# Mask folded into the score matmul, turned scores from rows packed by DMA, in a conditioned attention and FFN block

## The chip, the cores and the metric

The kernel runs on one core of a Trainium2 chip. The metric is the device time of one execution in microseconds (us). The kernel before takes 434.54 us in the median of three runs (433.82 to 436.23). TensorE is the matmul engine (PE in the rows, PEld its weight load), VectorE is DVE, ScalarE is ACT, GpSimd is POOL and SyncE is SP; a q behind an engine's name stands for its queue of instructions.

## The reference

Eight sequences of 128 tokens with 512 channels pass through a conditioning matmul (one of 8 weights for each sequence), attention, a linear layer with LoRA and a gated FFN with quantised weights. Only the attention is touched:

```python
q = (hidden_states @ wq.T).reshape(b, s, N_HEADS, HEAD_DIM).transpose(0, 2, 1, 3)   # 32 heads of 16
k = (hidden_states @ wk.T).reshape(b, s, N_KV_HEADS, HEAD_DIM).transpose(0, 2, 1, 3) # 8 key heads
q = q * cos[None, None] + _rotate_half(q) * sin[None, None]
k = k * cos[None, None] + _rotate_half(k) * sin[None, None]
scores = jnp.einsum('bhqd,bhkd->bhqk', q, k) / math.sqrt(HEAD_DIM)
masked = jnp.where(causal[None, None], scores, NEG)
...
attn = jax.nn.softmax(final, axis=-1)
out = jnp.einsum('bhqk,bhkd->bhqd', attn, v)
```

With 128 tokens the chunk selection leaves every causal key allowed, so the attention is plain causal softmax attention.

## The kernel before

The eight sequences are worked off in two halves of four (index i, `HALVES`), so that one matmul has 4 x 128 = 512 token columns. In each half TensorE does the conditioning (L913), the projections of k, q and v (L892 to L894, three products of high and low parts), the attention, the output projection, the linear layer and the FFN. All tensors are channel-major: partitions hold channels, columns hold tokens. There is no scheduler; each engine's instructions stand in the order of the code, with semaphores between them.

The attention of a half goes sequence by sequence (b = 0 to 3). It has two passes over the scores.

- First pass, `scores(s)`: for 4 key heads and one query head per group, queries on the partitions and 4 x 128 keys as columns. A matmul with the identity writes the causal mask into the bank (L959), a second one adds the products (L960) of `qhh` (high part of the queries) and `khl` (keys, of which each of the four heads is kept in turn, other rows zero). VectorE takes the maximum (L727, `maxima`). After the eight matmuls of a sequence `turn_max(b)` (L967) turns the maxima on TensorE, and `store_shift(b)` (L736, VectorE) writes the negative maxima into rows 64 to 95 of the operand `qlm`; ScalarE copies them for the other heads (L459).
- Second pass, `scores_turned(s)`: keys on the partitions, 4 x 128 query columns, for each of the 8 key heads two matmuls: high parts (L986), then low parts and the shift (L987, 96 rows, from `ksel` and `qlm`). ScalarE takes the exponential (L486), GpSimd zeroes what is not causal (L619), and `values` (L1002, L1005) sums values and weights: four matmuls side by side for each line, in two steps c = 0 and 1 for each sequence. VectorE takes the reciprocal (L745), GpSimd and ScalarE normalise and split (L602, L471, L606).

The operands of both passes are made at the start of a half. VectorE and GpSimd rotate k and q (`rotate`); four DMAs of SP (L312) bring k twice into both halves of the partitions; ScalarE rounds (`k_hi`, `k_masked`, `q_hi`), VectorE takes the remainders (`k_lo`, `q_lo`, L719). Four GpSimd DMAs (L589) put a head selector into `ksel`, two more (L596) the masked keys. Behind its four DMAs SP then issues eight LoRA loads (L319, L321) and, in the first half, two weight loads (L339); after these it waits for the end of the attention.

The order on TensorE is a list `ORDER` (32 scores, with `turn_max(b)` put behind the second score of the next sequence). Before the first turned score 11 of its entries are issued; after turned score s all entries up to number 13 + s + 1 + s // 8 (`LEAD` is 13). `values(b - 1, c)` stands behind turned scores 0 and 2 of sequence b. `keep_warm` (L899) issues matmuls whose result is not used.

## Time and profile before

| | before |
|---|---|
| median of 3 runs | 434.54 us |
| span of the profiled execution | 431.7 us |
| TensorE busy | 389.4 us (90%) |
| VectorE busy | 257.3 us (60%) |
| ScalarE busy | 184.9 us (43%) |
| GpSimd busy | 146.7 us (34%) |
| mean granted TensorE clock | 0.986 |

The span goes from the first to the last instruction of one execution taken by the profiler; for that execution no other time is given, and what lies around the span is read as the median minus the span, 2.8 us. A busy share is a mean over all stages. The granted clock is 1.0 at 2.4 GHz and 0.5 at 1.2 GHz. A time in brackets behind a row of the timeline is how long the engine sat idle before it, and what released it.

### The profile page before, as it was taken

How to read it: one execution, taken by the hardware profiler on the slowest of the kernel's cores; microseconds unless marked ns; L12 is line 12 of the kernel's file. 1: busy time of each engine (PE TensorE's matmuls, PEld its weight loads, DVE VectorE, ACT ScalarE, POOL GpSimd, SP SyncE). 2: the span in 40 equal slices, each digit the busy share in tenths (PEclk: the TensorE clock that was granted, in tenths of full speed). 3: DMA queues.
4: the chain of work that ended last, by engine and by line, in shares of the span. 5: the costliest groups of instructions: out<-in, count | busy, mean ns of one | idle time of the engine just before them, and what ended most of it. 6: DMA issues, size and time to landing. Idle time of an engine off the chain costs nothing.

```text
span 431.7 us, 5287 instructions
## 1 busy us (share of the span) xinstructions
PE 389.4 (90%) x1927; PEld 274.9 (64%) x1927; DVE 257.3 (60%) x375; ACT 184.9 (43%) x314; POOL 146.7 (34%) x159
## 2 busy tenths in 40 slices
PE   0989687999989999999998996899999999999894
PEld 0988334443468788887888852543347878888682
DVE  0056677475654658998241588747653256999525
ACT  1041773456363347665001086445634036667210
POOL 1008622357773002334020181335768100333400
PEclk9999988999999999999999999899999999999999
DMA  7933640000221733346068142000052023343002
GB/s 249 396 117 62 157 117 0 2 0 1 99 84 50 272 118 113 131 148 219 2 192 247 34 112 49 2 0 2 1 197 97 2 97 120 125 144 102 23 0 98
DMA packets 18907, 42.94 MB, mean 99 GB/s; under 512 B 2242, under 2 KB 9922, under 8 KB 17218
## 3 DMA queue, kind: packets, MB, share of 16 engines
q1 hardware_dynamic: 15474, 39.11, 26.6%
q0 software_dynamic: 2496, 3.15, 3.9%
q10 hardware_dynamic: 912, 0.35, 0.3%
q8 instruction: 15, 0.25, 0.2%
q14 instruction: 10, 0.08, 0.1%
HBM read 36.31 MB, written 2.10 MB: 89 GB/s over the span
## 4 chain that ended last, share of the span: by engine, by line
PE 69%; DVE 9%; ACT 7%; DMA 5%; issue 4%; POOL 3%; SPq 1%; ACTq 1%; DVEq 0%; POOLq 0%
PE bank L1098 9%; PE bank L1099 9%; PE bank L913 6%; PE bank L959 4%; PE bank L986 4%; PE bank L960 3%; PE bank L892 3%; PE bank L1128 3%; PE bank L1129 3%; PE bank L893 3%; PE bank L894 3%; PE bank L1002 3%; PE bank L987 3%; PE bank L1005 2%; PE bank L1103 2%
## 5 line engine op out<-in xcount | busy, mean ns | idle before, releaser
L1098 PE MATMUL bank<-arena,wf 128*128 128x512 f32 x176 | 68.8, 391 | 0.0
L1099 PE MATMUL bank<-arena,wf 128*128 128x512 f32 x176 | 68.5, 389 | 0.0
L619 POOL TENSOR_SCALAR_AFFINE_SELECT slots<-slots 128x512 f32<-128x512 f32 x64 | 39.9, 633 | 60.3 <-ACT slots L486 60.2
L727 DVE TENSOR_REDUCE mx<-bank 128x4 f32<-128x512 f32 x64 | 42.7, 681 | 25.3 <-PE bank L960 25.0
L486 ACT ACTIVATE slots<-bank 128x512 f32<-128x512 f32 x64 | 37.4, 596 | 28.4 <-PE bank L987 15.4
L517 ACT ACTIVATE wf<-stage 128x512 fp32r<-128x512 int32 x32 | 20.1, 634 | 58.4 <-PE bank L1103 40.8
L960 PE MATMUL bank<-arena 128*128 128x512 f32 x64 | 39.0, 629 | 0.0
L639 POOL TENSOR_TENSOR xc<-slots,xc 128x512 fp32r<-128x512 f32 x8 | 11.1, 1382 | 78.8 <-ACT xc L534 78.8
L745 DVE RECIPROCAL nrm<-bank 128x128 f32<-128x128 f32 x32 | 28.7, 929 | 15.2 <-PE bank L1005 15.0
L1098 PEld LDWEIGHTS bank<-arena,wf 128*128 128x128 f32 x176 | 33.0, 188 | 7.2
L1099 PEld LDWEIGHTS bank<-arena,wf 128*128 128x128 f32 x176 | 33.0, 188 | 7.1
L986 PE MATMUL bank<-arena 128*128 128x512 f32 x64 | 29.4, 460 | 7.2 <-DVE qlm L736 5.5
L959 PE MATMUL bank<-maskq,eyeb 128*128 128x512 bf16 x64 | 26.8, 419 | 8.8 <-ACT arena L433 4.2
L849 DVE SCALAR_TENSOR_TENSOR slots<-slots 128x512 f32<-128x512 f32 x22 | 32.8, 1493 | 0.8
L639 POOL TENSOR_TENSOR arena<-slots,arena 128x512 fp32r<-128x512 f32 x14 | 20.0, 1432 | 29.8 <-ACT arena L534 29.8
L838 DVE TENSOR_SCALAR wf<-stage 128x512 fp32r<-128x512 int32 x34 | 17.3, 516 | 21.0 <-PE bank L1129 13.6
L986 PEld LDWEIGHTS bank<-arena 128*128 128x128 f32 x64 | 12.5, 195 | 26.2 <-issue 18.0
L899 PE MATMUL bank<-maskq,eyeb 128*128 128x512 bf16 x71 | 19.1, 402 | 11.0 <-DVE headsel L651 11.0
L1128 PE MATMUL bank<-arena,wf 128*128 128x512 f32 x56 | 22.2, 397 | 2.8 <-DVE wf L838 2.8
L959 PEld LDWEIGHTS bank<-maskq,eyeb 128*128 128x128 bf16 x64 | 6.6, 103 | 28.3 <-issue 21.2
L1129 PE MATMUL bank<-arena,wf 128*128 128x512 f32 x56 | 21.8, 390 | 0.0
L444 ACT ACTIVATE arena<-slots 64x512 fp32r<-64x512 f32 x32 | 20.1, 627 | 0.7
(144 smaller groups left out, 850.1 us busy)
## 6 DMA issues: line engine op xcount, KB each, us to landing
stage<-in_gu_q_dram SPq DMA_DIRECT2D x22, 512.0 KB, 3.7
stage<-in_dn_q_dram SPq DMA_DIRECT2D x10, 512.0 KB, 3.3
stage<-in_cond_w_dram SPq DMA_DIRECT2D x4, 1024.0 KB, 8.4
raw<-in_cond_w_dram SPq DMA_DIRECT2D x4, 1024.0 KB, 8.6
xres<-in_xT_dram SPq DMA_DIRECT2D x8, 256.0 KB, 4.2
arena<-arena POOLq DMA_DIRECT2D x4, 512.0 KB, 4.6
stage<-in_c_w_dram SPq DMA_DIRECT2D x2, 1024.0 KB, 5.0
out_dram<-slots SPq DMA_DIRECT2D x8, 256.0 KB, 5.3
```

Of the source, the lines that this page charges most:

```text
L486: nc.scalar.activation(slots[:, n, :], bank[ST_BANK[n % 2]][:, :], ACT.Exp, scale=QK_SCALE).then_inc(s_exp, 1)
L619: nc.gpsimd.affine_select(out=p, in_=p, compare_op=ALU.is_ge, fill=0.0, base=0, pattern=[[0, GROUPS], [1, S]], channel_multiplier=-1).then ...
L639: nc.gpsimd.tensor_tensor(hid(n, 1), slots[:, U_SLOT[n % 4], :], f(hid(n, 0)), ALU.subtract).then_inc(s_hlo, 1)
L727: nc.vector.tensor_reduce(mx[:, b % 2, 4 * t:4 * t + 4, j], bank[at][:, :].rearrange("p (g k) -> p g k", g=4), AX_X, ALU.max).then_inc(s_m ...
L849: nc.vector.scalar_tensor_tensor(out=u, in0=th, scalar=0.5, in1=u, op0=ALU.mult, op1=ALU.mult).then_inc(s_h, 1)
L959: mm(ps[:, :], eyeb[:, :], maskq[:, :], start=True, stop=False)
L960: mm(ps[:, :], qhh[:, t, j, S * b:S * b + S], khl[:, 4 * t:4 * t + 4, S * b:S * b + S], start=False, stop=True).then_inc(s_S, 1)
L986: mm(ps[:, :], khl[:, g, tokens], qhh[:, g // 4, :, tokens], start=True, stop=False)
L1098: mm(ps[w][:, :], wt[:, w, k, :], xb[:, 0, k, :], start=(k == 0), stop=False)
L1099: mm(ps[w][:, :], wt[:, w, k, :], xb[:, 1, k, :], start=False, stop=(k == KB - 1))
L1128: mm(bank[4 + o][:, :], wt, hid(n, 0), start=(n == 0), stop=False)
L1129: last = mm(bank[4 + o][:, :], wt, hid(n, 1), start=False, stop=(n == I_TILES - 1))
```

## The change

The mask matmul of the first pass is gone: the operands `sq` and `sk` hold 64 rows of queries or keys and, in the other 64 rows, rows of a table whose products are the mask. GpSimd copies these table rows into both operands by four DMAs for each half. ScalarE fills a table of four copies at the start, and makes half as many copies of the queries.

The second pass has one matmul of 49 rows for each key head. Rows 64 r to 64 r + 48 of `k4` and `q4` hold the high part, the low part and again the high part of the keys against high, high and low part of the queries (16 rows each), and one row of ones against the negative maxima. To bring the 16 channels of a head together, SP issues 30 DMAs from SBUF to SBUF for each half: 6 for k and 6 for each of the four query groups, each from 64 partitions x 512 numbers into 16 partitions x 4 x 512 numbers. The negative maxima go into the row by two more DMAs of SP for each sequence (`load_shift`). The first turned score of a half waits for all 30 (`s_pack`), the first of each sequence for its maxima rows (`s_srow`). The weights of k and q and the rotation tables are permuted on the host to fit.

```diff
+        with nc.sbuf_tensor("sk0", [P, GROUPS, T], F32R) as sk0:
...
-        qhh = arena[:, 0:4096].rearrange("p (t j n) -> p t j n", t=2, j=GROUPS)
+        sq = arena[:, 0:4096].rearrange("p (t j n) -> p t j n", t=2, j=GROUPS)
         x1 = arena[:, 0:4096].rearrange("p (a k n) -> p a k n", a=2, k=KB)
-        khl = arena[:, 4096:8192].rearrange("p (g n) -> p g n", g=NKV)
-        ksel = arena[:, 8192:12288].rearrange("p (g n) -> p g n", g=NKV)
+        q4 = arena[:, 4096:12288].rearrange("p (m j n) -> p m j n", m=PAIRS, j=GROUPS)
...
+        def packed(tile, r, c):
+            return f(tile[64 * r + HD * c:64 * r + HD * c + HD])
...
+                sp.wait_ge(s_khi, i + 1)
+                for r in range(2):
+                    for c in (0, 2):
+                        sp.dma_start(packed(k4, r, c), f(khi[64 * r:64 * r + 64, :])).then_inc(s_pack, 16)
+                sp.wait_ge(s_klo, i + 1)
+                for r in range(2):
+                    sp.dma_start(packed(k4, r, 1), slots[64 * r:64 * r + 64, 2, :]).then_inc(s_pack, 16)
+                for j in range(GROUPS):
+                    sp.wait_ge(s_qhi, i * 8 + 2 * j + 2)
                     for r in range(2):
-                        sp.dma_start(kdup[t][64 * r:64 * r + 64, :],
-                                     slots[64 * t:64 * t + 64, 2, :]).then_inc(s_kdup[t], 16)
+                        for c in (0, 1):
+                            sp.dma_start(packed(q4[:, :, j, :], r, c),
+                                         f(sq[64 * r:64 * r + 64, r, j, :])).then_inc(s_pack, 16)
+                    sp.wait_ge(s_qlo, i * 8 + 2 * j + 2)
+                    for r in range(2):
+                        sp.dma_start(packed(q4[:, :, j, :], r, 2), slots[64 * r:64 * r + 64, 4 + j, :]).then_inc(s_pack, 16)
...
+                def load_shift(b):
+                    sp.wait_ge(s_shift, i * NB + b + 1)
+                    for r in range(2):
+                        row = 64 * r + 3 * HD
+                        sp.dma_start(f(q4[row:row + 1, :, :, S * b:S * b + S]),
+                                     f(shift[4 * GROUPS * r:4 * GROUPS * r + 4 * GROUPS, b % 2, :])
+                                     ).then_inc(s_srow[b % 2], 16)
...
-                def k_hi(t):
-                    act.wait_ge(s_kdup[t], 32 * (i + 1))
-                    nc.scalar.activation(khi[64:128, t, :], kdup[t][64:128, :], ACT.Copy).then_inc(s_khi, 1)
+                def k_hi():
+                    act.wait_ge(s_krope, i + 1)
+                    nc.scalar.activation(khi[:, :], slots[:, 2, :], ACT.Copy).then_inc(s_khi, 1)
                 def k_masked(t):
-                    act.wait_ge(s_klo, i * 2 + t + 1)
+                    act.wait_ge(s_khi, i + 1)
                     for g in range(4):
-                        nc.scalar.activation(khl[:, 4 * t + g, :], kdup[t], ACT.Copy,
-                                             scale=keyrow[:, g:g + 1]).then_inc(s_km, 1)
+                        nc.scalar.activation(sk[t][64 * t:64 * t + 64, g, :], f(khi[64 * t:64 * t + 64, :]), ACT.Copy,
+                                             scale=keyrow[64 * t:64 * t + 64, g:g + 1]).then_inc(s_km, 1)
                 def q_hi(j):
...
                         act.wait_ge(s_projlo, KB)
                     for t in range(2):
-                        for r in (t, 1 - t):
-                            nc.scalar.activation(qhh[64 * r:64 * r + 64, t, j, :], slots[64 * t:64 * t + 64, 4 + j, :],
-                                                 ACT.Copy).then_inc(s_qhi, 1)
-                k_hi(0)
-                k_hi(1)
+                        nc.scalar.activation(sq[64 * t:64 * t + 64, t, j, :], slots[64 * t:64 * t + 64, 4 + j, :],
+                                             ACT.Copy).then_inc(s_qhi, 1)
+                k_hi()
...
-                def copy_shift(b):
-                    act.wait_ge(s_shift, i * NB + b + 1)
-                    nc.scalar.activation(qlm[1][64:64 + NH, :, S * b:S * b + S],
-                                         f(qlm[0][64:64 + NH, :, S * b:S * b + S]), ACT.Copy).then_inc(s_shift2, 1)
...
-                for b in range(NB):
-                    pool.dma_start(ksel[64:64 + NH, :, S * b:S * b + S], headsel[:, :, :]).then_inc(s_sel, 16)
+                else:
+                    pool.wait_ge(s_projlo, KB)
+                for t in range(2):
+                    other = slice(64 - 64 * t, 128 - 64 * t)
+                    for dst, src in ((sq[other, t, :, :], maskqr), (sk[t][other, :, :], maskkr)):
+                        pool.dma_start(dst, src[other, :].rearrange("p (o n) -> p o n", o=1).broadcast_to(
+                            [64, GROUPS, T])).then_inc(s_mrows, 16)
...
-                def k_lo(t):
-                    dve.wait_ge(s_khi, i * 2 + t + 1)
-                    nc.vector.tensor_tensor(kdup[t][64:128, :], kdup[t][64:128, :], f(khi[64:128, t, :]),
+                def k_lo():
+                    dve.wait_ge(s_khi, i + 1)
+                    nc.vector.tensor_tensor(slots[:, 2, :].bitcast(F32R), slots[:, 2, :], f(khi[:, :]),
                                             ALU.subtract).then_inc(s_klo, 1)
                 def q_lo(j):
-                    dve.wait_ge(s_qhi, i * 16 + 4 * j + 3)
+                    dve.wait_ge(s_qhi, i * 8 + 2 * j + 2)
                     for t in range(2):
-                        nc.vector.tensor_tensor(qlm[t][0:64, j, :], slots[64 * t:64 * t + 64, 4 + j, :],
-                                                f(qhh[64 * t:64 * t + 64, t, j, :]), ALU.subtract).then_inc(s_qlo, 1)
+                        x = slots[64 * t:64 * t + 64, 4 + j, :]
+                        nc.vector.tensor_tensor(x.bitcast(F32R), x, f(sq[64 * t:64 * t + 64, t, j, :]),
+                                                ALU.subtract).then_inc(s_qlo, 1)
...
-                    mt = bank[at][0:NH, 0:S].rearrange("h (o q) -> h o q", o=1).broadcast_to([NH, GROUPS, S])
-                    sel = headcol[:, :].rearrange("h (j o) -> h j o", o=1).broadcast_to([NH, GROUPS, S])
-                    nc.vector.tensor_tensor(qlm[0][64:64 + NH, :, S * b:S * b + S], mt, sel,
+                    if b > 1:
+                        dve.wait_ge(s_srow[b % 2], 32 * (2 * i + b // 2))
+                    elif i:
+                        dve.wait_ge(s_srow[b % 2], 32 * 2 * i)
+                    nc.vector.tensor_scalar(shift[:, b % 2, :], bank[at][0:NH, 0:S], -1.0, None,
...
-            pe.wait_ge(s_init, 3)
+                    mm(bank[k][:, :], eyeb[:, :], eyeb[:, :].rearrange("p (o n) -> p o n", o=1).broadcast_to([P, NB, S]),
+                       start=True, stop=True)
+            pe.wait_ge(s_init, 2)
...
+                        pe.wait_ge(s_mrows, (i + 1) * 64)
                         pe.wait_ge(s_km, i * 8 + 4 * t + 4)
-                        pe.wait_ge(s_qhi, i * 16 + 4 * j + 2 * t + 2)
+                        pe.wait_ge(s_qhi, i * 8 + 2 * j + t + 1)
                     bank_read(n)
-                    mm(ps[:, :], eyeb[:, :], maskq[:, :], start=True, stop=False)
-                    mm(ps[:, :], qhh[:, t, j, S * b:S * b + S], khl[:, 4 * t:4 * t + 4, S * b:S * b + S],
-                       start=False, stop=True).then_inc(s_S, 1)
+                    mm(ps[:, :], sq[:, t, j, S * b:S * b + S], sk[t][:, :, S * b:S * b + S],
+                       start=True, stop=True).then_inc(s_S, 1)
...
-                        pe.wait_ge(s_ksel[g // 4], i * 16 + 16)
-                        pe.wait_ge(s_sel, (i + 1) * 16 * NB)
-                        pe.wait_ge(s_qlo, i * 8 + 8)
+                        pe.wait_ge(s_pack, (i + 1) * 16 * 6 * ROT)
                     if s % 8 == 0:
-                        pe.wait_ge(s_shift, i * NB + b + 1)
-                    if g // 4 and ST_ORDER.index(4) == s % 8:
-                        pe.wait_ge(s_shift2, i * NB + b + 1)
+                        pe.wait_ge(s_srow[b % 2], 32 * (2 * i + b // 2 + 1))
                     if s >= 2:
                         pe.wait_ge(s_exp, i * 32 + s - 1)
                     tokens = slice(S * b, S * b + S)
-                    mm(ps[:, :], khl[:, g, tokens], qhh[:, g // 4, :, tokens], start=True, stop=False)
-                    mm(ps[:, :], ksel[0:64 + NH, g, tokens], qlm[g // 4][0:64 + NH, :, tokens],
-                       start=False, stop=True).then_inc(s_ST, 1)
+                    rows = slice(64 * (g // 4), 64 * (g // 4) + 3 * HD + 1)
+                    mm(ps[:, :], k4[rows, g % 4, tokens], q4[rows, g % 4, :, tokens],
+                       start=True, stop=True).then_inc(s_ST, 1)
...
+    turn = np.arange(HD).reshape(2, 2, HD // 4).transpose(1, 0, 2).reshape(HD)
+    def spread(w):
+        return w.reshape(2, 4, HD, H)[:, :, turn].transpose(0, 2, 1, 3).reshape(P, H)
...
```

SyncE, half 0, from its transfers of the keys on: before, four copies of k, then the eight LoRA loads (the names are target and source of a transfer, with the target's shape).

```order
L312 DMA slots<-slots 64x512 x2
L312 DMA nrm<-slots 64x512 x2
L318 TENSOR_LOAD ids_sb
L318 ISA x2
L319 ISA
L319 DMA loraA<-in_c_A_dram 128x128
```

The same place now; the last four rows stand behind the eight LoRA loads and the two weight loads.

```order
L295 DMA k<-khi 16x4x512 x4
L298 DMA k<-slots 16x4x512 x2
L303 DMA arena<-arena 16x4x512 x4
L307 DMA arena<-slots 16x4x512 x2
```

What was 4 transfers ahead of the LoRA loads is 30 (the last two rows stand four times), and the maxima rows come behind those loads, in the same queue.

TensorE around `turn_max(1)` (L967), which stands between turned scores 6 and 7: before, with two matmuls for a score of either pass.

```order
L959 MATMUL bank4<-maskq,eyeb 128x512
L960 MATMUL bank4<-arena 128x512
L986 MATMUL bank6<-arena 128x512
L987 MATMUL bank6<-wf,arena 128x512
L967 MATMUL bank5<-eyef,mx 32x128
L986 MATMUL bank7<-arena 128x512
L987 MATMUL bank7<-wf,arena 128x512
L959 MATMUL bank3<-maskq,eyeb 128x512
L960 MATMUL bank3<-arena 128x512
L986 MATMUL bank6<-arena 128x512
```

The same place now.

```order
L960 MATMUL bank4<-wf,arena 128x512
L983 MATMUL bank6<-arena,k4 128x512
L967 MATMUL bank5<-eyef,mx 32x128
L983 MATMUL bank7<-arena,k4 128x512
L960 MATMUL bank3<-sk0,arena 128x512
L983 MATMUL bank6<-arena,k4 128x512
```

The order of the scores is the same; between the turned maxima and the first turned score of the next sequence (the last row) four matmuls have become two.

## Rows read from the trace of the kernel before

**Rows 1.** Timeline, TensorE: start and length (us), line, operands, count, idle before.

```profile
67.39 0.47 PE L986 MATMUL bank<-arena 128*128 128x512 f32 x1 [2.75 <-DVE qlm L736]
...
77.27 0.50 PE L986 MATMUL bank<-arena 128*128 128x512 f32 x1
...
89.20 0.50 PE L986 MATMUL bank<-arena 128*128 128x512 f32 x1
...
100.65 0.47 PE L986 MATMUL bank<-arena 128*128 128x512 f32 x1
...
112.86 1.04 PE L1005 MATMUL bank<-slots,ones 128*32 128x512 f32 x8
...
271.27 0.47 PE L986 MATMUL bank<-arena 128*128 128x512 f32 x1 [2.75 <-DVE qlm L736]
```

**Rows 2.** Timeline, TensorE, one step of sequence 0: two turned, two score matmuls, the next.

```profile
72.79 0.40 PE L986 MATMUL bank<-arena 128*128 128x512 f32 x1
...
73.73 0.40 PE L986 MATMUL bank<-arena 128*128 128x512 f32 x1
...
78.86 1.06 PE L1002 MATMUL bank<-slots,vpad 128*32 128x512 f32 x8
...
80.71 0.50 PE L986 MATMUL bank<-arena 128*128 128x512 f32 x1
```

**Rows 3.** Groups of instructions: busy us, mean ns of one, idle before them.

```profile
L727 DVE TENSOR_REDUCE mx<-bank 128x4 f32<-128x512 f32 x64 | 42.7, 681 | 25.3 <-PE bank L960 25.0
L619 POOL TENSOR_SCALAR_AFFINE_SELECT slots<-slots 128x512 f32<-128x512 f32 x64 | 39.9, 633 | 60.3 <-ACT slots L486 60.2
L486 ACT ACTIVATE slots<-bank 128x512 f32<-128x512 f32 x64 | 37.4, 596 | 28.4 <-PE bank L987 15.4 <-PE bank L1005 12.8
```

**Rows 4.** Timeline, SyncE, start of half 1: starts, issue times.

```profile
245.30 1.16 SPq L312 DMA_DIRECT2D slots<-slots  x2
246.51 1.25 SPq L312 DMA_DIRECT2D nrm<-slots  x2
248.53 0.37 SPq L319 DMA_DIRECT2D loraA<-in_c_A_dram  x1
...
253.72 0.37 SPq L321 DMA_DIRECT2D loraB<-in_c_B_dram  x1
```

**Rows 5.** Stretches: length, busy of each engine (count), granted clock, DMA share, GB/s.

```profile
42.00:43.00 1.00, 1.00 (x6) 0.84 (x5) 0.04 (x1) 0.00 (x0) 0.92 (x2) 1.00 1.18 206
...
54.00:55.00 1.00, 0.67 (x2) 0.32 (x2) 0.22 (x1) 1.00 (x3) 0.92 (x2) 0.63 0.94 363
...
68.00:69.00 1.00, 1.00 (x5) 0.48 (x4) 0.03 (x1) 0.60 (x1) 0.15 (x1) 0.50 0.00 0
...
70.00:71.00 1.00, 1.00 (x4) 0.71 (x3) 0.82 (x2) 0.00 (x0) 0.00 (x0) 0.50 0.00 0
...
247.00:248.00 1.00, 1.00 (x6) 0.83 (x5) 0.74 (x2) 0.00 (x0) 0.92 (x2) 1.00 0.92 209
```

**Rows 6.** DMA issues: transfer, queue, count, KB each, median us to landing.

```profile
arena<-arena POOLq DMA_DIRECT2D x4, 512.0 KB, 4.6
...
arena<-headsel POOLq DMA_DIRECT2D x8, 128.0 KB, 7.1
...
slots<-slots SPq DMA_DIRECT2D x4, 128.0 KB, 3.0
...
loraA<-in_c_A_dram SPq DMA_DIRECT2D x8, 64.0 KB, 1.8
```

**Rows 7.** Timeline, VectorE: maxima two in a row; `store_shift`.

```profile
65.25 1.28 DVE L727 TENSOR_REDUCE mx<-bank 128x4 f32<-128x512 f32 x2
66.56 0.68 DVE L736 TENSOR_TENSOR qlm<-bank,headcol 32x512 fp32r<-32x512 f32 x1
```

**Rows 8.** Timeline, GpSimd, sequence 3, half 0.

```profile
104.61 1.28 POOL L602 TENSOR_TENSOR nrm<-pv,nrm 128x512 f32<-128x512 f32 x1
...
108.94 2.98 POOL L619 TENSOR_SCALAR_AFFINE_SELECT slots<-slots 128x512 f32<-128x512 f32 x5
```

94 lines of the change are left out of this document (45 added, 49 removed).

## The prediction

> **What bounds the kernel now.** I read the page first: TensorE is busy for 90% of the span at a mean clock of 0.986, the others 34 to 60%. Then the timeline of TensorE through the attention of half 0. Its marks are the first turned score of each sequence: 67.39, 77.27, 89.20 and 100.65, (271.27 is the first of half 1), and the end of the last `values` at 112.86 + 1.04 = 113.90 [rows 1]. So the four sequences take 9.9, 11.9, 11.5 and 13.2 us, 46.5 together. One step of sequence 0 (two turned, two score matmuls) takes 73.73 - 72.79 = 0.94 us, thus 0.235 for a matmul of 512 columns at full clock, and one `values` step 80.71 - 78.86 = 1.85 us [rows 2]. Eight steps and two of `values` are 11.2 us: TensorE bounds sequences 1 and 2. The maxima (64 of 681 ns), exponentials (596 ns) and selects (633 ns) [rows 3] fit beside it. In sequence 3 the chain is another: GpSimd's normalisation at 104.61, and after it the last five selects to 111.9 [rows 8], with `values` behind. The start of the stage is bound elsewhere too: TensorE sits idle for 2.75 us in both halves until `store_shift` is done [rows 1, 7].
>
> **What the change takes away.** 64 mask matmuls and 64 second turned matmuls, 128 x 0.235 = 30 us of TensorE at full clock. That time comes back only while nothing else is late, so I go through each sequence (T is its first turned score).
>
> Sequence 0: `turn_max(1)` stands behind turned score 6, and eight maxima go ahead of it. VectorE does two in 1.28 us with a little overlap [rows 7], so 0.6 each: 0.6 + 8 x 0.6 = 5.4, and 0.3 to 0.4 for the smaller `store_shift`: T + 5.7. Today the next turned score starts at once. Now the row must be carried by two DMAs of SP. Issue took 0.37 us (LoRA) to 0.6 us (L312) each [rows 4], landing 1.8 us for the smallest transfers [rows 6], 3.0 for L312's. Two issues and a landing make 2.5 to 4.2 us; I take 3.1. Sequence 0 then lasts 8.8 us. Sequence 1: 7 turned and 7 scores (3.3), two `values` (3.7), some 0.7 of waiting for ScalarE, 0.7 for turn and `store_shift`, 3.1 for the row: 11.5. Sequence 2: VectorE also has four reciprocals, `turn_max(3)` comes at 6.7, the row lands at 10.1. Sequence 3 keeps its GpSimd chain, whose links are not touched: 12.8. Sum 43.2, a gain of 3.3 us for each half of the 15 that TensorE is freed of. What is queued behind the waiting turned score is everything on TensorE, the next scores and `values` too, and all other engines wait for those.
>
> These waits have a second price. After the 2.75 us of idling the granted clock is 0.50 at 68 and still at 70 us [rows 5], about 3.5 us at 1.2 GHz in which a matmul takes twice as long. The new waits of sequences 0 to 1 and 1 to 2 are about 3 us long, so near the same. If each brings a slow stretch, the four sequences come to about 47.4, a loss of 0.9. I take the middle, a gain of 1.2 us for each half, and keep 3.3 (5.1 with the shortest landing) and -0.9 as ends.
>
> **What it adds: the packing.** Each half gets 30 transfers of 128 KB by SP, and the first turned score waits for all of them. The issue alone is 0.6 us (1.16 for two [rows 4]), 18 us. The question is how long each occupies the DMA engines. L312 lands on 64 partitions, the head selector on 32; while both run (42 to 43 us) or L312 alone (247 to 248) the engines are full (0.92 to 1.18) and move only 206 to 209 GB/s, where loads to 128 partitions reach 363 at a share of 0.94 [rows 5]. So the receiving side limits. At 209 GB/s a transfer of 131,072 bytes takes 0.63 us: the lower bound, as if 16 partitions took what 32 do. The upper bound: the most that a row shows going into one partition is 206 / 32 = 6.4 GB/s, and 16 of them take 103 GB/s, 1.27 us. The new transfers land on 16 partitions. No row shows that; I take 1.27, because the engines are already full at half of the rate and no row shows a partition that takes more. 30 x 1.27 = 38 us for each half; at the lower bound 19.
>
> The Trainium skill ("SBUF — State Buffer", section on door 1, the DMA port swizzle) says that the rate depends on how many of 16 ports the partitions reach, with 196 GB/s measured for partitions 0 to 63 but 104 for 0 to 15. The first agrees with the 209 of rows 5; no run shows the second. An estimate by it is 131,072 / 104 = 1.26 us, 37.8 for 30, and the total of my forecast; by the rate of L312's row alone it would be that of the first rival.
>
> Half 1: L312 starts at 245.30 [rows 4]; now a copy of 0.6 stands ahead, the first transfer runs from about 246.5, the 30th ends at 284.5. Behind them in the same queue come the eight LoRA loads (5.6 us of issue [rows 4], mostly hidden while the packs drain; 0.5 MB, 2.0 us) and only then the maxima rows, 1.8: 288.3 against 271.27 [rows 1], +17.0. The maxima themselves are no longer late: ScalarE loses the wait for L312 and half of its copies, so `store_shift` comes some 4 us sooner than now, which is worth nothing.
>
> Half 0: GpSimd first issues four mask transfers of 512 KB (64 partitions, 2.1 MB: 10 us at 209 GB/s; a single one took 4.6 [rows 6]) at 38 to 41 us, on the same engines. The packs start at 41. 39 + 10 + 38 = 87 if they simply add, 79 if the masks hide wholly; I take 84. Then the LoRA loads 2.0, the two weight loads that stand ahead of the maxima rows (960 KB at the 363 GB/s of rows 5, 2.7) and 1.8: 90.5 against 67.39, +23.1. In half 1 they are issued when the conditioning is done and run under the projections.
>
> Start of the kernel: the first TensorE instruction no longer waits for the head selector, but the first weights bound it: -0.3. The mask copies on ScalarE (1.2 us at 10 us) and a fill on GpSimd (2 us at 2 us) lie in idle time. Behind the attention nothing changes; all that follows waits for its end, so a delay goes through one to one.
>
> **Sum.** 17.0 + 23.1 - 2 x 1.2 - 0.3 = +37.4. 431.7 + 37.4 = 469.1; with the 2.8 us around the span, 471.9. The median of the runs shown, 434.54, is the profiled execution plus these 2.8.
>
> **Rivals.**
> 1. Transfers into 16 partitions cost what L312's did, 0.63 us. Then half 1 is bound by SP's issue and by `q_lo`, which waits on VectorE behind maxima: 30 issues take 18 us, some 4 more go in waits for `q_lo` (an estimate from the pace of the maxima), so the last pack is issued at 268, the LoRA loads by 273.9, rows at 277.0: +5.8. Half 0: 39 + 10 + 19 = 68, + 2.0 + 2.7 + 1.8 + 0.6 for the row's own issue = 75.1: +7.7. Total 431.7 + 13.5 - 2.4 - 0.3 + 2.8 = 445.3. For it: between 64 and 32 partitions no loss is seen. Against: from 128 to 64 there is.
> 2. Faster: packs into different groups of 16 partitions overlap each other, issues take 0.37 us as for LoRA, rows land after 2.4. Place: the first turned score of each half. It would come 3.6 and 4.0 us later, and each half would win back 5.1: 7.6 - 10.2 - 0.3 = -2.9, thus 431.6. It decides from a delay under 5.1 us for each half. Against it: eight LoRA loads (5.6 us of issue) always stand between the last pack and the first row.
> 3. In between, with two groups of partitions overlapping in part, 0.9 to 1.1 us a transfer: 455 to 465.
>
> A chance of no difference remains if 1 and 2 mix.
>
> **Chances.** Forecast 0.50 (472, itself 462 to 485: masks fully added +3, waits at the low clock +4, LoRA issue not hidden +5). Rival 1 0.26 (439 to 452, with the 3.3 or -0.9 for each half). Rival 3 0.14. Faster 0.05. Within 0.5% (2.2 us, about what a measurement of this kernel tells from no change) 0.05. Slower 0.90. The range 441 to 484 leaves out the two small cases and the tails of the forecast.
>
> **What would show it.** Right: the packs' landing times grow along a half, since a queue builds up; DMA share near 1 at 100 GB/s for over 30 us from 246 us on; TensorE idle over 10 us ahead of the first turned score of each half; idle of 2.5 to 3.5 us ahead of that of sequences 1 and 2, released by the maxima rows. Wrong: about 200 GB/s in that stretch (rival 1), idle under 3 us there (rival 2), or a first turned score that waits for the maxima rows' LoRA loads and not for packs. The forecast falls if a pack takes 0.9 us or less.

## The result, and the profile after

The changed kernel takes 476.8 us in the median against 434.5 before: ratio 1.102, 95% interval 1.094 to 1.111. The forecast was 472, in a range of 441 to 484. The sign and nearly the size are right, but two terms of the sum were far off and cancelled each other. Most of what follows is about them. Times of single stages come from one profiled execution of each kernel, which can lie off the median of its kernel: by +3.5 us for the changed kernel, -4.4 without the maxima row, +3.7 with 128 rows and no row, +5.7 with the mask matmul back, +4.8 for the kernel before without its mask, and by about 2 us at most for the others.

The timeline of TensorE in the changed kernel (start and length in us, line, operands, shape, count, idle before it and what ended it), at the same marks as [rows 1]:

```profile
79.23 0.76 PE L983 MATMUL bank<-arena,k 49*128 49x512 f32 x1 [16.86 <-DMA arena<-shift]
...
92.64 0.79 PE L983 MATMUL bank<-arena,k 49*128 49x512 f32 x1 [1.34 <-DMA arena<-shift]
...
107.24 0.78 PE L983 MATMUL bank<-arena,k 49*128 49x512 f32 x1 [1.92 <-DMA arena<-shift]
...
124.70 0.79 PE L983 MATMUL bank<-arena,k 49*128 49x512 f32 x1 [0.58 <-DMA arena<-shift]
...
141.41 1.05 PE L1001 MATMUL bank<-slots,ones 128*32 128x512 f32 x8
...
307.73 0.76 PE L983 MATMUL bank<-arena,k 49*128 49x512 f32 x1 [13.69 <-DMA arena<-shift]
...
363.96 1.07 PE L1001 MATMUL bank<-slots,ones 128*32 128x512 f32 x8
```

Put beside [rows 1], the profiled executions (span 478.6 against 431.7, +46.9) part as follows. The ends of the sequences are 141.41 + 1.05 = 142.46 and 363.96 + 1.07 = 365.03; those of before are 113.90 and, read the same way, 317.76.

| stretch | before | after | difference | forecast |
|---|---|---|---|---|
| start to first turned score, half 0 | 67.4 | 79.2 | +11.8 | +22.8 |
| four sequences, half 0 | 46.5 | 63.2 | +16.7 | -1.2 |
| to the first turned score of half 1 | 157.4 | 165.3 | +7.9 | +17.0 |
| four sequences, half 1 | 46.5 | 57.3 | +10.8 | -1.2 |
| behind them | 113.9 | 113.6 | -0.4 | 0 |

The stretches ahead of the first turned scores, which hold the packs, the LoRA and weight loads and the first maxima row, grew by 19.7 us instead of 39.8. The sequences, forecast to win 2.4, lost 27.5. The page of the changed kernel says where to look:

```profile
span 478.6 us, 5066 instructions
...
PE 402.1 (84%) x1799; PEld 270.2 (56%) x1799; DVE 251.7 (53%) x371; ACT 169.9 (36%) x290; POOL 147.9 (31%) x156
...
PEclk9999865595579899999999998558888999999998
...
L983 PE MATMUL bank<-arena,k 49*128 49x512 f32 x64 | 39.2, 639 | 42.6 <-DMA arena<-shift 37.7
...
L983 PEld LDWEIGHTS bank<-arena,k 49*128 49x128 f32 x64 | 14.4, 232 | 74.3 <-issue 53.9
```

TensorE runs 128 matmuls fewer (1799 against 1927 on the page of before), and yet is busy for 402.1 us instead of 389.4. The clock row falls to 5 in both attention stages; in before's it never falls under 8 (mean 0.880 against 0.986). A 49-row matmul has a mean of 639 ns, and ahead of its weight loads the loader stood idle for 53.9 us with "issue" as the reason, that is for nothing the profile names. One step at full clock shows it. First TensorE's matmuls, then its weight loads, changed kernel; in the loads' rows the bracket is the idle time of the loader before each:

```profile
98.03 0.50 PE L960 MATMUL bank<-wf,arena 128*128 128x512 f32 x1
98.45 0.50 PE L983 MATMUL bank<-arena,k 49*128 49x512 f32 x1
98.88 0.50 PE L960 MATMUL bank<-sk,arena 128*128 128x512 f32 x1
...
98.03 0.19 PEld L960 LDWEIGHTS bank<-wf,arena 128*128 128x128 f32 x1 [0.25 <-issue]
98.45 0.18 PEld L983 LDWEIGHTS bank<-arena,k 49*128 49x128 f32 x1 [0.24 <-ACT slots L490]
98.88 0.19 PEld L960 LDWEIGHTS bank<-sk,arena 128*128 128x128 f32 x1 [0.25 <-issue]
```

The loads of the kernel before, in the step of [rows 2]:

```profile
72.56 0.19 PEld L986 LDWEIGHTS bank<-arena 128*128 128x128 f32 x1
72.79 0.19 PEld L987 LDWEIGHTS bank<-wf,arena 96*128 96x128 f32 x1
...
73.27 0.20 PEld L960 LDWEIGHTS bank<-arena 128*128 128x128 f32 x1
73.50 0.19 PEld L986 LDWEIGHTS bank<-arena 128*128 128x128 f32 x1
73.73 0.19 PEld L987 LDWEIGHTS bank<-qlm,arena 96*128 96x128 f32 x1
```

Before, the loads of L960, L986 and L987 follow at 0.23 us, the pace of the matmuls, with no pause: each runs beside the matmul ahead. (The only pause in a step, 0.28 us, stands ahead of the mask's load, left out here, whose 0.10 us are then made up.) Now one load comes every 0.43 us and the loader stands still for 0.24 to 0.25 us in between, the length of one matmul. Load and matmul take turns: 0.235 + 0.19 = 0.43 us instead of 0.235, and two of them take 0.85 us, nearly what four took. At the lower clock, 0.50 in all of 80 to 96 us, it is worse:

```profile
82.22 0.79 PE L960 MATMUL bank<-wf,arena 128*128 128x512 f32 x1
82.95 0.79 PE L983 MATMUL bank<-arena,k 49*128 49x512 f32 x1
83.67 0.79 PE L960 MATMUL bank<-sk,arena 128*128 128x512 f32 x1
...
80.00:96.00 16.00, 14.66 (x28) 5.75 (x32) 7.62 (x12) 4.78 (x8) 5.10 (x8) 0.50 0.00 1
```

Here it is 0.72 us a matmul. The last row is a stretch as in [rows 5]: TensorE counts as busy for 14.66 of 16 us, the clock is 0.50 throughout. Before, the clock was back at 1.00 from 72 us on, under 5 us after its single idle time; here it comes back at 97.0.

The packs, read from SyncE's timeline of half 0 and two stretches of half 1 in the changed kernel:

```profile
50.78 2.79 SPq L303 DMA_DIRECT2D arena<-arena  x4
53.61 1.25 SPq L307 DMA_DIRECT2D arena<-slots  x2
...
67.70 0.36 SPq L313 DMA_DIRECT2D loraA<-in_c_A_dram  x1
...
74.92 1.24 SPq L322 DMA_DIRECT2D arena<-shift  x2
...
290.00:294.00 4.00, 2.86 (x13) 1.41 (x11) 3.91 (x7) 0.00 (x0) 0.00 (x0) 1.00 1.08 176
298.00:302.00 4.00, 0.00 (x0) 0.00 (x0) 0.00 (x0) 0.00 (x0) 0.00 (x0) 0.50 1.09 181
```

SyncE issues a pack of q in 0.62 to 0.72 us; the six of k, issued while the mask rows' transfers ran, stand at 39.6 to 50.7 us. In half 1 the DMA engines are full (shares 1.08 and 1.09) and move 176 to 181 GB/s, so a pack of 131,072 bytes takes 0.72 to 0.74 us of them, not 1.27. In half 0 they are not even full, and 201 GB/s is near what the issue lets through (131,072 bytes / 0.63 us = 208):

```profile
64.00:68.00 4.00, 0.00 (x0) 0.00 (x0) 1.56 (x5) 0.00 (x0) 0.00 (x0) 0.50 0.83 201
68.00:72.00 4.00, 0.00 (x0) 0.00 (x0) 0.00 (x0) 0.00 (x0) 0.00 (x0) 0.50 0.32 80
```

The last pack of half 0 is issued at 66.8 us and landed by about 70 (the median from issue to landing is 3.9 us). LoRA loads, two weight loads and then the first maxima row follow it in the queue, the row at 74.92.

### The profile page after: what moved, and what is told of

It is laid out like the page before. It is cut to its first block, busy times and chain, and to the rows that moved or that the text cites. A ratio compares the mean times of both kernels' runs of the same rounds, so it can differ in the third digit from the quotient of the medians.

```text
span 478.6 us, 5066 instructions
## 1 busy us (share of the span) xinstructions
PE 402.1 (84%) x1799; PEld 270.2 (56%) x1799; DVE 251.7 (53%) x371; ACT 169.9 (36%) x290; POOL 147.9 (31%) x156
## 4 chain that ended last, share of the span: by engine, by line
PE 61%; SPq 11%; DVE 7%; DMA 6%; POOL 5%; issue 5%; ACT 3%; ACTq 1%; DVEq 0%; POOLq 0%
PE bank L1095 8%; PE bank L1094 8%; PE bank L983 5%; PE bank L998 4%; PE bank L960 4%; PE bank L913 4%; PE bank L1001 4%; SPq L303 4%; PE bank L891 3%; PE bank L1124 3%; PE bank L893 3%; PE bank L1125 3%; PE bank L892 3%; DMA arena<-shift 3%; DMA stage<-in_cond_w_dram 2%
## 5 line engine op out<-in xcount | busy, mean ns | idle before, releaser
L983 PE MATMUL bank<-arena,k 49*128 49x512 f32 x64 | 39.2, 639 | 42.6 <-DMA arena<-shift 37.7
L983 PEld LDWEIGHTS bank<-arena,k 49*128 49x128 f32 x64 | 14.4, 232 | 74.3 <-issue 53.9
L898 PE MATMUL bank<-eyeb 128*128 128x512 bf16 x71 | 19.1, 402 | 11.1 <-DVE eyeb L650 11.1
L837 DVE TENSOR_SCALAR wf<-stage 128x512 fp32r<-128x512 int32 x34 | 17.3, 517 | 20.5 <-PE bank L1125 13.6
L998 PE MATMUL bank<-slots,vpad 128*32 128x512 f32 x128 | 25.8, 889 | 0.0
L960 PE MATMUL bank<-sk,arena 128*128 128x512 f32 x32 | 20.6, 645 | 4.7 <-DMA wf<-maskkr 4.7
L1001 PE MATMUL bank<-slots,ones 128*32 128x512 f32 x128 | 24.0, 828 | 0.0
L960 PE MATMUL bank<-wf,arena 128*128 128x512 f32 x32 | 19.6, 613 | 3.6 <-DVE mx L725 3.6
```

The costliest lines, as they stand in the source:

```text
L960: mm(ps[:, :], sq[:, t, j, S * b:S * b + S], sk[t][:, :, S * b:S * b + S], start=True, stop=True).then_inc(s_S, 1)
L983: mm(ps[:, :], k4[rows, g % 4, tokens], q4[rows, g % 4, :, tokens], start=True, stop=True).then_inc(s_ST, 1)
L998: mm(bank[0][32 * m:32 * m + 32, :], vpad[:, b, 2 * m + c, :], slots[:, 4 * c + m, :], start=(c == 0), stop=(c == 1), tile_position=(0, 32 ...
L1001: last = mm(bank[1 + b % 2][32 * m:32 * m + 32, :], ones2[:, c, :], slots[:, 4 * c + m, :], start=(c == 0), stop=(c == 1), tile_position=( ...
```

## The experiments

Two theories stood against each other. A: the sequences lose because a 49-row matmul beside 128-row ones exposes the weight loads. B: they lose because each waits for its row by DMA. With both goes a question about the clock. All changes were made to the changed kernel but for the two named "before". Times of profiled executions are told by the marks of the table above. The ratios are to the kernel before as it was run beside each (medians 431.5 to 434.0 us).

One thing differs from execution to execution without an edit to it: the rate at which the DMA engines move the packs. In half 0 it is 195 to 217 GB/s in the changed kernel, in the first experiment below and in "both together", but 135 to 149 without the maxima row and 127 to 134 with the first row ahead of the LoRA loads. In half 1 it is 172 to 183 in the changed kernel and 167 to 176 without the row, but 130 to 142 in the first experiment, in "both together" and with the row ahead. A pack thus costs between 0.63 us (the issue) and about 1.0 us, and two stretches ahead of a first turned score that no edit tells apart can differ by 3 us (168.4 in the first experiment, 165.3 in the changed kernel). What sets the rate is open.

**Turned scores over 128 rows.** The products are no longer the packed scores; everything else stays.

```diff
-mm(ps[:, :], k4[rows, g % 4, tokens], q4[rows, g % 4, :, tokens],
+mm(ps[:, :], k4[:, g % 4, tokens], sq[:, g // 4, :, tokens],
```

> The changed kernel, but each turned score is a matmul over 128 rows (k4 against sq instead of 49 rows of k4 against q4); the turned scores hold other numbers. Packs, maxima rows and all waits stay. Theory A (what was added in the sequences is the weight load, which shows next to a 49-row matmul: 0.43 us from matmul to matmul at full clock instead of 0.235): the interval falls to 0.235, the first turned scores stay at 79 and 308 us, the four sequences shrink from 63 and 57 us to about 47 each, total 448 to 455 us. Rival B (the waits for the maxima rows hold the clock at 1.2 GHz, the load is a side effect): intervals of 0.45 in long stretches at clock 0.5, total 465 to 475 us.

456.5 us, 1.054 (1.048 to 1.061) of before: 20 us faster than the changed kernel and just above the 448 to 455 that were expected. The sequences take 47.1 and 47.3 us instead of 63.2 and 57.3; the first turned scores stand at 80.14 and 295.65. The same two matmuls in its timeline, at full clock, are 0.34 us apart, further on in a run of them 0.24 (95.68 and 95.92), and the second weight load starts 0.11 us behind the first:

```profile
92.82 0.50 PE L983 MATMUL bank<-arena,k 128*128 128x512 f32 x1
93.16 0.40 PE L960 MATMUL bank<-sk,arena 128*128 128x512 f32 x1
...
92.82 0.19 PEld L983 LDWEIGHTS bank<-arena,k 128*128 128x128 f32 x1 [0.55 <-ACT slots L490]
92.93 0.19 PEld L960 LDWEIGHTS bank<-sk,arena 128*128 128x128 f32 x1
```

More than twice the rows are multiplied, and it is faster: 26 of the 27.5 us that the sequences lost come back. Not all of that is the exposed load itself, as the clock comes back sooner too, though TensorE sat idle for 17.54 us ahead of this first turned score (16.86 in the changed kernel). The stretch, a view of TensorE alone:

```profile
84.00:88.00 4.00, 2.94 (x10) 0.95 0.00 1
```

The clock is at 1.00 from 84.2 on here, 4.1 us after the first turned score, and from 97.0 in the changed kernel, 17.8 us after it; in half 1 it is 3.8 and 18.0 us. Theory A does not say why the sequences only came back to 47 with a third of the work gone. (The 168.4 us to half 1's first turned score, against 165.3, come with packs at 131 to 141 GB/s.)

**No maxima row.** The row's transfers are dropped, the matmul has 48 rows, and the shift is not applied; the first turned score of a sequence waits for `store_shift` alone.

```diff
-for b in range(NB):
-    load_shift(b)
...
-pe.wait_ge(s_srow[b % 2], 32 * (2 * i + b // 2 + 1))
+pe.wait_ge(s_shift, i * NB + b + 1)
...
-rows = slice(64 * (g // 4), 64 * (g // 4) + 3 * HD + 1)
+rows = slice(64 * (g // 4), 64 * (g // 4) + 3 * HD)
```

> The changed kernel without the row of maxima: no transfer of it, 48 rows in the turned matmul, the first turned score of a sequence waits for the maxima on VectorE as before; the softmax is left unshifted. Theory A: first turned score at about 70 us (end of the packs) instead of 79, in half 1 some 6 us sooner, the waits of 1.3 to 1.9 us ahead of sequences 1 and 2 go, intervals of 0.43 us stay: total 448 to 456 us. Rival B: with the waits the low clock goes too, sequences of 46 us, total 435 to 445 us.

455.2 us, 1.056 (1.049 to 1.062). First turned scores 73.13 and 286.81, sequences 54.2 and 48.7. So the row costs too: 9.0 and 8.6 us in the sequences, 6.1 and 5.8 ahead of them (165.3 - 159.5). The 73.13, for which 70 was expected, and with it the 6.1, hold the slow packs of this execution; with packs at 207 GB/s the next experiment has 70.45. The idle times ahead of the three later sequences were only 1.34, 1.92 and 0.58 us in half 0, 3.8 together. The rest of the 9.0 came with them without being a wait; the mean clock is 0.917 against 0.880. Behind the first turned score, though, the clock comes back as late as with the row, after 17.9 and 15.9 us.

**Both together.**

```diff
+mm(ps[:, :], k4[:, g % 4, tokens], sq[:, g // 4, :, tokens],
...
+pe.wait_ge(s_shift, i * NB + b + 1)
```

> The changed kernel with the turned matmul over all 128 rows (k4 against sq: its products are no longer the packed scores) and without the maxima row and its transfers (the shift isn't applied): both edits tried before, together. Theory: with the 49-row matmul gone the four sequences took 47.1 and 47.3 us although a third of TensorE's work had left; what kept them there is the wait of each sequence's first turned score for its row. If so, they take 43 to 44 us here (what the kernel before takes without its mask matmul: 43.5), the first turned score of half 0 stands near 73 and the run is near 446 us (456.5 less 3.5 a half, less some 3 before the first turned score). Rival: the row's wait was hidden and the vector engine holds the sequences at 47: then only the 3 us before the first turned score go, 453 us.

429.3 us, 0.990 (0.985 to 0.995): 1% under the kernel before, and far under the 446 that was expected. Sequences 42.3 and 40.1 us, first turned scores 70.45 and 277.63. The theory that the row kept the first experiment at 47 holds, but it priced the row too low: 43 to 44 was expected in the sequences, and ahead of them 9.7 and 3.5 us went, where 3 were expected in all. The rates of the packs are alike in these two executions, so these are the better prices for the row ahead of the sequences. The four kernels form a square:

| sequences, half 0 / half 1 | row by DMA | no row |
|---|---|---|
| 49 (48) rows | 63.2 / 57.3 | 54.2 / 48.7 |
| 128 rows | 47.1 / 47.3 | 42.3 / 40.1 |

The narrow matmul costs 8.6 to 16.1 us a half, the row 4.8 to 9.0. Both are dearest in each other's company, where the mean clock is lowest too (0.880, against 0.917, 0.933 and 0.945).

**Before, with one narrow matmul.** The kernel before, its second turned matmul over 49 rows instead of 96 (part of the low products and of the shift is left out). No pack, no row, no new wait.

```diff
-mm(ps[:, :], ksel[0:64 + NH, g, tokens], qlm[g // 4][0:64 + NH, :, tokens],
+mm(ps[:, :], ksel[0:3 * HD + 1, g, tokens], qlm[g // 4][0:3 * HD + 1, :, tokens],
```

> The kernel before, with the second turned matmul over 49 rows instead of 96 (the shift and part of the low products are left out). Nothing else differs, no transfer, no wait. Theory A (a matmul of 49 rows next to one of 128 rows shows the weight load both ways): 64 x 2 x 0.19 = 24 us more on TensorE, of which 10 to 20 lie on the path: total 445 to 455 us. Rival B (row count is indifferent): same time within 0.5%.

451.0 us, 1.046 (1.034 to 1.059). Sequences 55.9 and 54.7 instead of 46.5: half as many rows, 17.6 us more. Its weight loads show where:

```profile
84.08 0.18 PEld L987 LDWEIGHTS bank<-qlm,arena 49*128 49x128 f32 x1 [0.24 <-issue]
84.50 0.10 PEld L959 LDWEIGHTS bank<-maskq,eyeb 128*128 128x128 bf16 x1 [0.24 <-issue]
84.51 0.20 PEld L960 LDWEIGHTS bank<-arena 128*128 128x128 f32 x1
84.73 0.19 PEld L986 LDWEIGHTS bank<-arena 128*128 128x128 f32 x1
```

A pause of 0.24 us stands ahead of the narrow load, which has none at 96 rows (72.79 above); the wide loads of L960 and L986 have none either. This step is the first behind `values`. Further on a step, from one turned score's first matmul to the next (74.31, 75.52, 76.72), takes 1.21 us instead of the 0.94 of [rows 2]: the narrow matmul starts 0.32 us behind the one ahead of it instead of 0.23, and the one behind it follows after 0.43 instead of 0.24. These 0.27 us, 64 times, are 17.3 of the 17.6. The mean clock stays at 0.970, and the clock is back at 1.00 by 6.2 and 5.0 us after the first turned scores (3.9 and 4.9 in the kernel before), so this is nearly the price of the exposed loads alone.

**Packs that land on 64 partitions.** Without the row as above, and each pack's destination spread over 64 partitions instead of 16, matmuls over 64 rows (the products change).

```diff
-sp.dma_start(packed(k4, r, c), f(khi[64 * r:64 * r + 64, :]))
+sp.dma_start(f(k4[64 * r:64 * r + 64, c, :]), f(khi[64 * r:64 * r + 64, :]))
...
+rows = slice(64 * (g // 4), 64 * (g // 4) + 64)
```

> As the kernel without the row of maxima, but each of the 30 packs lands on 64 partitions x 512 instead of 16 x 4 x 512 (64 rows in the turned matmul, other numbers). If landing on 16 partitions is what slows the packs (1.27 us as forecast, or 0.73 by the 180 GB/s seen in half 1), the first turned score comes sooner than without the row alone: by 15 us at 1.27, by at most 3 us at 0.73; the total follows. If issue (0.63 us each) is the limit, nothing changes (under 1 us).

441.5 us, 1.021 (1.013 to 1.029), against 455.2 with 16 partitions. First turned score 67.87 instead of 73.13, more than the 3 us that 0.73 a pack would allow; 157.3 instead of 159.5 us between the halves. (The profiled executions differ by 9.3 us: half 0's sequences took 4.7 us less as well and half 1's 2.8 more, for which I have no cause. The medians differ by 13.7, since the profiled execution without the row lies 4.4 under its median.) The pages' DMA rows, first with 64 partitions, then with 16 (KB each, median us to landing), and stretches of packs, again 64 first:

```profile
arena<-arena SPq DMA_DIRECT2D x32, 128.0 KB, 2.3
...
60.00:64.00 4.00, 0.00 (x0) 0.00 (x0) 2.86 (x7) 0.00 (x0) 0.00 (x0) 0.65 0.89 205
```

```profile
arena<-arena SPq DMA_DIRECT2D x32, 128.0 KB, 4.1
...
278.00:282.00 4.00, 0.00 (x0) 0.00 (x0) 2.41 (x6) 0.00 (x0) 0.00 (x0) 0.60 1.08 170
...
68.00:72.00 4.00, 0.00 (x0) 0.00 (x0) 0.00 (x0) 0.00 (x0) 0.00 (x0) 0.50 1.12 141
```

205 GB/s at a share of 0.89 is all that SyncE's issue lets through, in both halves (199 to 205); with 16 partitions the engines are the limit in this execution, at 170 in half 1 and 141 in half 0. So landing on 16 partitions does cost, a fifth to a third here and next to nothing in the changed kernel's half 0 (201 at 0.83), but in no run a half. In the timeline a 64-row matmul beside a 128-row one is also 0.43 us from the next at full clock (90.11, 90.54, 90.96): so 64 rows still count as narrow and 96 no longer do; nothing between them was run. The clock comes back late here too, after 17.2 and 18.6 us.

**The first row ahead of the LoRA loads.**

```diff
+load_shift(0)
...
-for b in range(NB):
+for b in range(1, NB):
     load_shift(b)
```

> The changed kernel with the maxima rows of sequence 0 issued ahead of the LoRA loads and the two weight loads instead of behind them. If the queue of SyncE delays the first turned score, it comes 8 to 9 us sooner in half 0 (70.5) and 6 us in half 1, total 458 to 464 us. Rival: the LoRA loads now delay the rows of sequence 1, and half of it is given back, 465 to 470; if the packs are the limit, no gain.

471.6 us, 1.090 (1.082 to 1.099): 5 us better, less than was expected, most of it in half 0's sequences (58.6 instead of 63.2). The first turned scores miss the expectation: half 0's comes only 2.9 us sooner (76.37, for 70.5), and half 1's stretch is 167.2, even longer. SyncE does issue the row 6.2 us earlier, but it lands late:

```profile
68.74 1.24 SPq L313 DMA_DIRECT2D arena<-shift  x2
...
76.37 0.76 PE L985 MATMUL bank<-arena,k 49*128 49x512 f32 x1 [13.37 <-DMA arena<-shift]
```

6.4 us pass from the second issue's end to the matmul, where the changed kernel needed 79.23 - 76.16 = 3.1. In this execution the packs issued before still drain: the engines are full (share 1.09 to 1.10) at 127 to 134 GB/s from 64 to 74 us, and in half 1 at 131 to 142 from 276 to 300. In the changed kernel they moved 201 and were down to a share of 0.32 from 68 us on, so there nothing but the queue (LoRA loads, weight loads, row) stood between about 70 us and 79.23. The slow packs took up what the new order had freed. Rate and order can't be parted in this run, and what the order would win with packs at 201 GB/s isn't shown.

**No packs of q.** 128 rows as in the first experiment, and the 24 q packs of each half are not issued (the matmul doesn't read them).

```diff
-for c in (0, 1):
-    sp.dma_start(packed(q4[:, :, j, :], r, c), f(sq[64 * r:64 * r + 64, r, j, :])).then_inc(s_pack, 16)
...
-for r in range(2):
-    sp.dma_start(packed(q4[:, :, j, :], r, 2), slots[64 * r:64 * r + 64, 4 + j, :]).then_inc(s_pack, 16)
```

> The changed kernel with the turned matmul over 128 rows (as the first experiment of this study) and without the 24 packs of q in each half (q4 keeps old data; the matmul doesn't read it); the 6 packs of k, the mask rows and the maxima row's transfer stay. It prices the 24 packs before the first turned score. Theory (a pack costs 0.63 us of SyncE's issue and 0.73 to 0.75 us of full DMA engines, and the packs set the first turned score): the first turned score of half 0 moves from 80.1 back to what the row and the score chain allow, 68 to 71 us, and the stretch from the end of half 0's sequences to half 1's first turned score from 168.4 (this kernel's in its first form) to 158 to 161 us; run 437 to 442 us. Rival 1 (the six k packs and the mask rows, which share the queues' time, hold it instead): half 0's first turned score stays above 75 us and the run above 447 us. Rival 2 (each pack really takes 1.27 us, and part of it had been hidden behind the score chain): the same gain as the theory, but the k packs, which stay, then take over 5 us to land even without the q packs behind them.

448.6 us, 1.039 (1.031 to 1.047), against 456.5 with them. Half 0's first turned score moves from 80.14 to 75.08, half 1's stretch from 168.4 to 159.8. The stretch of half 1 is what the theory expected (158 to 161); half 0 is not, and the total fell on the first rival's side, though not for its reason. SyncE's timeline:

```profile
63.73 0.37 SPq L307 DMA_DIRECT2D loraA<-in_c_A_dram  x1
...
70.24 0.42 SPq L337 DMA_DIRECT2D stage<-in_dB_dram  x1
70.72 11.47 SPq L316 DMA_DIRECT2D arena<-shift  x3
```

With no packs of q to send it still stands in its waits for the `q_lo`, issues the LoRA loads from 63.73 on and the weight loads to 70.66, and only then the row. So 24 packs are worth 5.1 us ahead of half 0's first turned score; behind them the queue's order shows. In half 1 they are worth 8.6 us at 131 to 141 GB/s, and 5.5 against the changed kernel's 165.3, whose packs ran at 172 to 183. (Its half 1 sequences took 52.4 us instead of 47.3, with stretches at a clock of 0.66; I have no cause for that.)

**Idle matmuls ahead of the first turned score.**

```diff
 issued = FIRST
+keep_warm(36, 0)
```

> The changed kernel with 36 idle bf16 matmuls (8.5 us at full clock) in each half just ahead of the first turned score, in the 13.7 to 16.9 us for which TensorE stands idle there. Theory 1 (the clock is at its lower level after T0 because TensorE stood idle before it): the sequences fall from 63.2 and 57.3 us to what the one 49-row matmul alone made of them in the kernel before, 55 to 56 us, and the run is 7 to 10 us shorter, near 468. Theory 2 (the lower clock comes from the sequences' own pauses and the short alternation, whatever came before): the run is the same within 2 us, with the low stretch merely moved. If the warm-up overran the wait, the first turned score would stand later than 79.2 and 307.7.

479.6 us against 476.8 (1.114, interval 1.104 to 1.124, of before): no gain. The sequences moved to 59.4 and 59.9 us, 3.8 less in half 0 and 2.6 more in half 1, and half 0's first turned score still had 8.94 us of idle ahead of it, since the idle matmuls ended before the row was there. The clock was held at 1.00 until 75.9 us, yet it is 0.50 again from 76 to 96. Theory 2 is nearer. With 8.9 and 6.7 us of idle left, this run alone doesn't test a TensorE that is busy without a break up to that point; but in the first experiment the clock came back within 4.1 us after 17.54 us of idle, so idle time ahead of the sequences doesn't suffice to keep the clock down in them.

**The mask matmul back.** A wide bf16 matmul ahead of each score matmul into the same bank, overwritten by it.

```diff
+mm(ps[:, :], eyeb[:, :], eyeb[:, :].rearrange("p (o n) -> p o n", o=1).broadcast_to([P, NB, S]), start=True, stop=True)
 mm(ps[:, :], sq[:, t, j, S * b:S * b + S], sk[t][:, :, S * b:S * b + S],
```

> The changed kernel with one more 128-row bf16 matmul ahead of each of the 64 score matmuls, into the same bank and overwritten by it: the TensorE work of the mask matmul that the fold removed, 64 matmuls of 0.235 us = 15.0 us at full clock. Theory (TensorE bounds the sequences through the exposed weight loads): the fold's saving is real and comes off a bound engine, so putting the work back adds most of it, of which about 50 scores of 64 lie in the sequences: +8 to +15 us, 485 to 494 us. Rival (the waits and the clock bound the sequences, and the extra work keeps the clock up): within 3 us of the changed kernel, 474 to 480 us.

474.0 us (469.4 to 479.7; 1.095, interval 1.083 to 1.106, of before), against 476.8. The theory expected 8 to 15 us more; the rival, 474 to 480, is nearer. The timeline shows how little 64 matmuls cost:

```profile
100.35 0.50 PE L985 MATMUL bank<-arena,k 49*128 49x512 f32 x1
100.78 0.39 PE L960 MATMUL bank<-eyeb 128*128 128x512 bf16 x1
100.82 0.58 PE L962 MATMUL bank<-wf,arena 128*128 128x512 f32 x1
101.33 0.50 PE L985 MATMUL bank<-arena,k 49*128 49x512 f32 x1
```

A step is 0.98 us with three matmuls, 0.85 with two: the third costs 0.13. A higher clock goes with it: its mean is 0.90 to 0.93 over the runs instead of 0.88 to 0.89. The clock comes back 20.2 us after the first turned score in half 0 and 4.8 us after it in half 1. In this kernel, what the fold took off TensorE bought nothing that these runs show.

**Before, without the mask.** The kernel before, no mask matmul: the maxima are taken over all keys. They only shift the exponent, and GpSimd's selects (L619) still mask the weights.

```diff
-mm(ps[:, :], eyeb[:, :], maskq[:, :], start=True, stop=False)
 mm(ps[:, :], qhh[:, t, j, S * b:S * b + S], khl[:, 4 * t:4 * t + 4, S * b:S * b + S],
-   start=False, stop=True).then_inc(s_S, 1)
+   start=True, stop=True).then_inc(s_S, 1)
```

> The kernel before without the mask matmul of the first pass: the maxima go over all keys instead of the causal ones, which shifts the exponent by more but leaves the softmax the same. It is what folding the mask can bring at most. 64 x 0.235 = 15 us of TensorE less; sequences 0 to 2 of each half are bound by TensorE, so 2 x 3 x 8 x 0.235 = 11 us of it shows: total 422 to 429 us. Rival: VectorE and the exponentials take over, 3 to 5 us only, 430 to 432.

427.4 us, 0.990 (0.985 to 0.995): 1% under the kernel before, by one edit, without a transfer. Sequences 43.55 and 43.4, 3.0 and 3.1 less. The same 64 matmuls that show no worth in the changed kernel are worth some 4 to 6 us here. (In the profiled execution the other stretches took 4.8 us more than before, as much as it lies above its median.)

## Why the prediction was right and wrong

**Right:** TensorE bound the sequences, and 30 us of its work did not come back as 30 us; where the mask matmul alone goes, 3.0 to 3.1 us a half do (the last experiment). The first turned score of each half waits for the packs' queue and then its row; idle 16.86 and 13.69 us there, over 10 as forecast. What follows the attention moved one to one (-0.4). The named second price of the row's wait, a slow clock, is real.

**Wrong, the price of a pack.** "I take 1.27, because the engines are already full at half of the rate". Engines that are full at 32 partitions said nothing about 16: at 16 the changed kernel's are as full in half 1 and move 172 to 183 GB/s, 0.72 to 0.76 us a pack, and in half 0 they keep up with the issue at 201. The dearest packs of any run, at 127 to 134 GB/s, took about 1.0 us, the third rival's price. For the changed kernel the prediction's own bar ("The forecast falls if a pack takes 0.9 us or less") was crossed, and of its marks "near 1 at 100 GB/s" was not seen. In half 0 the packs were in by about 70 us, where the forecast had 84; LoRA loads, weight loads and row then took 9 us, where it had 6.5. The first turned scores came 11.0 and 9.1 us too early for it; the first rival (+7.7 and +5.8) was nearer than the forecast (+23.1 and +17.0, less 0.3 at the start) to the measured +11.8 and +7.9. The figure of the Trainium skill for partitions 0 to 15, 104 GB/s ("SBUF — State Buffer", section on door 1), gave an estimate of 1.26 us for each pack. The runs don't refute it for one such group: consecutive packs here land in different groups of 16 partitions, and the rate measured is that of the mix. The forecast's 1.27, worked out from the rows, was likewise the price of a single group.

**Wrong, the sequences.** "128 x 0.235 = 30 us of TensorE at full clock" took the step of [rows 2] for a price per matmul that holds in any company. It holds for 96 and 128 rows. In the changed kernel a narrow matmul between wide ones takes 0.43 us, and so does the wide one, so two took 0.85 us, against 0.94 for the four before. At full clock little would have been won (0.09 us a step, 2.9 for the 32 steps of a half); at the lower clock (0.72 each, 1.45 a step) much is lost. The Trainium skill ("TensorE: Matmul & The Clock Gate", part 2, step by step) says that a weight load is pulled ahead of a running matmul if their row groups don't conflict or if it goes to the background weights. The loads of before, all over conflicting rows and 0.23 us apart, agree with the second half; those of the narrow matmul overlapped under neither. Part 3 of the same page of the Trainium skill says that loads overlap only where the row group differs; the loads of wide matmuls here, which do overlap, differ from that, and the measurement decides.

**Mis-sized, the rows.** Idle of 2.5 to 3.5 us ahead of sequences 1 and 2 was forecast; it was 1.3 to 1.9, and 2.2 in the first experiment, whose quicker TensorE reached the row sooner. The end of the range, -0.9 us a half for the slow clock, took each wait's slow stretch as about 3.5 us long, as after before's 2.75 us. In the changed kernel the clock stays at 0.50 from 80 to 96 us. The row cost 4.8 us a half or more, clock included, and 8.6 to 9.0 beside the narrow matmul.

**The sum.** 469.1 forecast for the span; -11.0 - 9.1 for the stretches ahead of the sequences, +17.9 + 12.0 for the sequences and -0.4 behind them give 478.5, measured 478.6. Without the second error it would have been 448.6, with the 2.8 around the span 451.4, in the first rival's 439 to 452; the number was met by luck.

**What keeps the clock down.** In the five kernels that put one narrow and one wide matmul in turn (the changed one, without the row, 64 partitions, first row ahead, idle matmuls) the clock is back at 1.00 only 15.9 to 19.5 us after a first turned score, with the row or without it. In the three with 128 rows in the turned matmul it takes 3.7 to 6.1 us, with 17.54 us of idle ahead or 7.45. The first experiment changes nothing but the turned matmul's rows and operands, so the narrow matmul is what delays it there.

**Open.** Why it does so only in this company: with one narrow matmul among three wide ones the clock is back after 5.0 to 6.2 us, and with the mask matmul back after 20.2 us in one half and 4.8 in the other. What sets the rate of the packs, 127 to 217 GB/s for the same transfers. And the 52.4 us in the run without q packs.

## What to carry to other kernels

Before narrowing a matmul's contraction, look at its neighbours: a weight load that ran beside the matmul ahead may stop doing so, and the loader's idle brackets show it at once. A matmul removed from a bound engine is worth what the step around it allows, about 3 us of 7.5 a half in the kernel before and nothing that shows in the changed one; ask first whether the operation is needed at all. And treat a forecast term by term against the trace even when its total fits.

## What was not expected of the hardware

- A matmul of 49 or 64 rows next to one of 128: 0.43 us each at full clock, and 0.72 at 1.2 GHz (49), against 0.235 for 128 next to 128 or 96. One of 49 rows among three wide ones adds 0.27 us a step. The weight load takes 0.18 to 0.19 us either way; only its place differs.
- Two 49-row matmuls in different row halves, one behind the other, start without the usual distance; the changed kernel's timeline gives one row for two, 0.54 us together:

```profile
345.89 0.54 PE L983 MATMUL bank<-arena,k 49*128 49x512 f32 x2
```

- TensorE counts as busy for 14.66 of 16 us and is granted 1.2 GHz all through (changed kernel, 80 to 96 us), with narrow and wide matmuls in turn; with the turned matmul over 128 rows it is granted 2.4 GHz from 4.1 us after the first turned score on, instead of 17.8.
- The same transfers of 128 KB onto alternating groups of 16 partitions run at 127 to 217 GB/s in different executions and halves, with nothing changed in them; onto 64 partitions they kept up with SyncE's issue at 199 to 205.
